# Eight attention units per turn in the loops of four engines instead of two

## The chip, the cores and the metric

The kernel runs on one core of one Trainium2 chip. The metric is the device time of one execution in microseconds (us), from the program's start to its end on that core. Of the kernel before, three timed runs gave 4246.54, 4248.99 and 4249.60 us; their median is 4248.99 us.

## The reference

The reference computes `x + attention(layernorm(x)) + experts(layernorm(x))` for x of shape (4, 2048, 512) in float32.

```python
def _L0_attn_ref(x, w_qkv, w_out, b_out, mask_logits):       # 16 heads of 32
    q, k, v = jnp.split(x @ w_qkv, 3, axis=-1)               # each to (B, H, S, dh)
    mask = jax.nn.sigmoid(mask_logits)
    q, k = _spectral_filter(q, mask), _spectral_filter(k, mask)   # rfft, times mask, irfft
    scores = jnp.einsum('bhqd,bhkd->bhqk', q, k) / math.sqrt(dh)
    attn = jax.nn.softmax(scores, axis=-1)
    out = jnp.einsum('bhqk,bhkd->bhqd', attn, v).transpose(0, 2, 1, 3).reshape(B, S, D)
    return out @ w_out + b_out
...
xn = _layernorm(x, axis=-1)
x = x + _L0_attn_ref(xn, ...) + _L0_ffn_ref(xn, ...)         # one of 8 experts, 100 tokens each
```

The change touches the softmax attention alone: scores, their row maxima, the exponentials, their sums, and the product with v.

## The kernel before, in words

`project` computes q, k, v and the gate; `route` handles the experts; `attend` is the attention; `finish_rows` multiplies by w_out and adds the parts. In time, attention takes the stretch from about 790 to 4035 us of the profile.

`attend` works through 64 units (`UNITS`). A unit is one chunk of 512 queries of one group of four heads of one batch; a group of four heads has 4 units (`CPB`), and there are 16 such groups (`QB`). A unit has 16 steps of 128 keys (`STEPS`), with 64 score matmuls, one per step and head.

Each engine has its own instruction stream, and semaphores order them:

- TensorE (`@block.tensor`, line 1214 on). The order of its work inside a unit is written out by hand as the string `ORDER`: S is one score matmul of the unit (L1254, three PSUM banks `ex` in rotation), G one group of two matmuls for the row maxima of the next unit (L846, two banks `mx` in rotation), V the four heads' product of one step with v (L1262; each in two matmuls of the trace), C the sum of the denominators of the unit before (L1273), T a transpose of the row maxima (L1238). From group EARLY on the G's belong to the next unit; the last eight G's of a unit belong to the one after it.
- ScalarE (`@block.scalar`) takes the exponential of each score tile (L1207), 64 in a unit, and copies the sums and denominators out of PSUM (L1178, L1184).
- VectorE (`@block.vector`) reduces each G to row maxima (`maxima`, L1090, 32 in a unit), then `row` (L1072); after the first group of the next unit `halves` writes the maxima as two float16 halves (L1079, L1081). Group 1 of a unit waits on TensorE until `halves` is done (semaphore `lo_made`).
- GpSimd (`@block.gpsimd`) adds the exponentials of nine steps up for the denominators (L1143), merges two more by DMA (L1125), and divides (L1117).
- SyncE issues the loads and stores. Its loop takes four units per turn.

A unit is written as a Python function and put into the program as many times as it is called. The loop of an engine (`Fori`) has two units in its body; one pair of units stands ahead of the loop, and on TensorE one more stands behind it. So TensorE's loop has 30 turns (L1321), and those of ScalarE (L1211), VectorE (L1099) and GpSimd (L1163) have 31. At the end of each turn stands one register update and one COMPARE_BRANCH, and at the head of the body the register operations that work out the semaphore values of the turn.

Of the kernel before, what the change touches and what calls it, by code (L numbers as in the profile page):

```python
# [850 lines left out]
def attend(nc, g):  # L851
# [31 lines left out]
    READ_SUMS_AT = 5  # L883
    CLOSE_AT = 22
    READ_DENOMINATORS_AT = CLOSE_AT + 0
    EARLY = 8
    LATE = 1

# [10 lines left out]
    with ExitStack() as ctx:  # L899
# [57 lines left out]
        with nc.Block() as block:  # L957
# [101 lines left out]
            @block.vector  # L1059
            def _(dve):  # L1060

                dve.sem_inc(mx_read, FREE_GR + GR)
                dve.sem_inc(inverted, 2)

                def invert(v):
                    dve.wait_ge(dense_in, v * (HQ * 16) + HQ * 16)
                    nc.vector.reciprocal(inv_dense[:, :], d_dense[:, :]).then_inc(inverted, 1)

                def row(v, u):

                    dve.wait_ge(mx_read, v * GR + (GR + FREE_GR))
                    nc.vector.tensor_reduce(out=row_max[:, :], in_=part[:, u, :].rearrange("p (r k) -> p r k", k=2),  # L1072
                                            op=ALU.max, axis=AX.X).then_inc(row_ready, 1)

                def halves(v, u):

                    turned = mx[(u * (GR + 1) + GR) % 2][0:HQ * QT, 0:P]
                    dve.wait_ge(row_turned, v + 1)
                    nc.vector.tensor_scalar(max_hi[:, u, :], turned, -1.0 / MSCALE, None, ALU.mult).then_inc(hi_made, 1)  # L1079
                    dve.wait_ge(hi_made, v + 1)  # L1080
                    nc.vector.scalar_tensor_tensor(out=max_lo[:, u, :], in0=turned, scalar=-1.0 / MSCALE, in1=max_hi[:, u, :],  # L1081
                                                   op0=ALU.mult, op1=ALU.subtract).then_inc(lo_made, 1)

                def maxima(v, u, before):

                    for n in range(GR):
                        if n == INVERT_AT and before:
                            invert(v - 2)
                        dve.wait_ge(mx_done, v * GR + (n + 1))
                        nc.vector.reduce_max(part[:, u, n:n + 1], mx[(u * (GR + 1) + n) % 2][:, :], AX.X).then_inc(mx_read, 1)  # L1090
                        if n == 0:
                            halves(v - 1, 1 - u)
                    row(v, u)

                row(0, 0)
                nc.vector.memset(ones[:, :], 1.0)
                nc.vector.memset(k_exp[KROWS:XROWS, CPB // 2:, :, :], MSCALE).then_inc(ones_set, 1)
                maxima(1, 1, False)
                with dve.Fori(1, UNITS // 2) as i:  # L1099
                    maxima(i * 2, 0, True)  # L1100
                    maxima(i * 2 + 1, 1, True)
                halves(UNITS - 1, 1)
                invert(UNITS - 2)
                invert(UNITS - 1)

            @block.gpsimd
            def _(pool):
                pool.sem_inc(on_pool, ADDS)
                nc.gpsimd.memset(k_exp[KROWS:XROWS, 0:CPB // 2, :, :], MSCALE).then_inc(ones_set, 1)
                pool.sem_inc(divided, 2)  # L1110

                def divide(v, v2, u):

                    pool.wait_ge(o_read, v + 3)
                    pool.wait_ge(inv_in, v * (HQ * 16) + HQ * 16)
                    pool.wait_ge(stored[u], v2 * 16 + 16)
                    nc.gpsimd.tensor_tensor(a_sb[:, u, :], o_sb[:, u, :], inv_sb[:, u, :], ALU.mult).then_inc(divided, 1)  # L1117

                def merge(v, j):

                    d = MERGED[j]
                    pool.wait_ge(p_ready, v * EXPS + (FREE_EX + HQ * (d + 2)))
                    pool.wait_ge(pv_done, v * STEPS + (FREE_PV + d + 1))
                    pool.sem_inc(merge_begun, 1)
                    pool.dma_start(probs[:, SLOT[d], :, :], probs[:, SLOT[d + 1], :, :], accum_op=ALU.add).then_inc(merged[j], 16)  # L1125

                def term(v, s):

                    if s in MERGED:
                        pool.wait_ge(merged[MERGED.index(s)], v * 16 + 16)  # L1130
                    else:
                        pool.wait_ge(p_ready, v * EXPS + (FREE_EX + HQ * (s + 1)))
                    return probs[:, SLOT[s], :, :]

                def add(v, u, n):

                    if n == 0:
                        pool.wait_ge(d_done, v + 1)
                        a = term(v, ADDED[0][1])
                    else:  # L1140
                        pool.wait_ge(on_pool, v * ADDS + (ADDS + n))
                        a = acc[:, u, :, :]
                    nc.gpsimd.tensor_tensor(acc[:, u, :, :], a, term(v, ADDED[n][0]), ALU.add).then_inc(on_pool, 1)  # L1143

                def unit(v, v2, u, before, settled):

                    add(v, u, 0)
                    add(v, u, 1)
                    if settled:
                        divide(v - 2, v2 - 1, u)  # L1150
                    merge(v, 0)
                    add(v, u, 2)
                    add(v, u, 3)
                    add(v, u, 4)
                    merge(v, 1)
                    add(v, u, 5)
                    add(v, u, 6)
                    add(v, u, 7)
                    add(v, u, 8)

                unit(0, 0, 0, False, False)
                unit(1, 0, 1, True, False)
                with pool.Fori(1, UNITS // 2) as i:  # L1163
                    unit(i * 2, i, 0, True, True)
                    unit(i * 2 + 1, i, 1, True, True)
                divide(UNITS - 2, UNITS // 2 - 1, 0)
                divide(UNITS - 1, UNITS // 2 - 1, 1)

            @block.scalar
            def _(act):  # L1170
# [15 lines left out]
                def unit(v, u, before):  # L1186
                    for s in range(STEPS):
                        for h in range(HQ):
                            n = HQ * s + h
                            if n == READ_SUMS_AT and before:  # L1190
                                read_o(v - 1, 1 - u)
                            if n == READ_DENOMINATORS_AT and before:
                                read_d(v - 1, 1 - u)
                            if h == 0:

                                at, back = slot_before(s)
                                act.wait_ge(pv_done, v * STEPS + (FREE_PV + at + 1 - back * STEPS))
                                if at in CLOSED:
                                    act.wait_ge(d_done, v + (3 - back))
                                elif at - 1 in MERGED:  # L1200
                                    if before or not back:
                                        act.wait_ge(merged[MERGED.index(at - 1)], v * 16 + 16 * (1 - back))
                                else:
                                    n_add = [at in terms for terms in ADDED].index(True)
                                    act.wait_ge(on_pool, v * ADDS + (ADDS * (1 - back) + n_add + 1))
                            act.wait_ge(ex_done, v * EXPS + (n + 1))
                            nc.scalar.activation(probs[:, SLOT[s], h, :], ex[position(n) % EXB][:, :], ACT.Exp, scale=SCALE).then_inc(p_ready, 1)  # L1207

                unit(0, 0, False)
                unit(1, 1, True)  # L1210
                with act.Fori(1, UNITS // 2) as i:  # L1211
                    unit(i * 2, 0, True)
                    unit(i * 2 + 1, 1, True)
                read_o(UNITS - 1, 1)
                read_d(UNITS - 1, 1)

# [1 line left out]
            def _(pe):  # L1218
# [88 lines left out]
                        elif work == "T" and after:  # L1307
                            turn_rows(v + 1, 1 - u)

                def pair(i, before=True, after=True):  # L1310
                    v = i * 2
                    unit(v, i, v // CPB, i, (v + 1) // CPB, (v + 2) // CPB, 0, before, True, after)
                    unit(v + 1, i, (v + 1) // CPB, i + 1, (v + 2) // CPB, (v + 3) // CPB, 1, True, after, after)

                max_group(1, 0, 0, 1, 0)
                turn_rows(0, 0)
                for n in range(1, EARLY):
                    max_group(1, 0, 0, 1, n)
                pe.wait_ge(ones_set, 2)
                pair(0, before=False)  # L1320
                with pe.Fori(1, UNITS // 2 - 1) as i:  # L1321
                    pair(i)
                pair(UNITS // 2 - 1, after=False)
                for s in range(STEPS - LATE, STEPS):
                    sums(UNITS - 1, 1, s)
                close(UNITS - 1, 1)
# [163 lines left out]
```

## Time and profile before

| | us |
|---|---|
| median of three runs | 4248.99 |
| the profiled execution, its own time | 4248.02 |
| its span, first to last instruction | 4246.3 |
| TensorE matmul busy in the span | 4014.1 (95%) |
| VectorE busy | 2828.3 (67%) |
| ScalarE busy | 2460.5 (58%) |
| GpSimd busy | 2914.2 (69%) |

The busy times are unions of the instructions of each engine. Register operations, branches and waits of an engine's sequencer are not counted as busy, but they have records of their own in the trace; a `q` behind an engine's name (ACTq, DVEq, PEldq) marks them. PEld is TensorE's weight load, and TensorE's sequencer records stand under it. Among the DMA queues of the page two are of kind "instruction": through them the engines' sequencers fetch program code.

### The profile page before, as it was taken

The numbers are of one execution on the slowest core, as the hardware profiler recorded it, in microseconds if no ns is written. First come the engines' busy times: TensorE is split into PE (matmuls) and PEld (weight loads), VectorE is DVE, ScalarE is ACT, GpSimd is POOL, SyncE is SP. The second block draws the span as 40 slices with busy tenths as digits, with TensorE's granted clock in tenths as the row PEclk, the third lists the DMA queues.
The fourth block names the chain that finished last, engine by engine and source line by source line (L and its number), as shares of the span: only waits on it lengthen the run. The fifth ranks groups of instructions, "written<-read, shape, count | busy, mean of one in ns | idle before, by whom it ended". The sixth has DMA issues, their size and how long they took to land. (4 is left out here: it accounts for less than half of the span.)

```text
span 4246.3 us, 76727 instructions
## 1 busy us (share of the span) xinstructions
PE 4014.1 (95%) x22852; PEld 1334.5 (31%) x22852; DVE 2828.3 (67%) x2936; ACT 2460.5 (58%) x4558; POOL 2914.2 (69%) x825
## 2 busy tenths in 40 slices
PE   5999995899999999999999999999999999999969
PEld 3444442222222222222222222222222222222224
DVE  4333336777777777777777777777777777777334
ACT  2222221476666666666666666666666666666711
POOL 0000001588888888888888888888888888888843
PEclk8999997899999999999999999999999999999989
DMA  3444433333343343433342433343333333333357
GB/s 115 141 135 133 141 123 97 79 78 90 81 98 84 90 97 83 98 81 94 80 101 69 109 80 95 80 100 81 94 84 90 80 90 87 95 84 88 65 206 276
DMA packets 289342, 432.26 MB, mean 102 GB/s; under 512 B 52320, under 2 KB 216672, under 8 KB 272512
## 3 DMA queue, kind: packets, MB, share of 16 engines
q1 hardware_dynamic: 256192, 259.45, 20.2%
q0 software_dynamic: 24320, 154.29, 17.3%
q10 hardware_dynamic: 8640, 16.78, 1.0%
q14 instruction: 167, 1.37, 0.1%
q8 instruction: 23, 0.38, 0.0%
HBM read 209.07 MB, written 102.83 MB: 73 GB/s over the span
## 5 line engine op out<-in xcount | busy, mean ns | idle before, releaser
L1090 DVE TENSOR_REDUCE part<-mx 128x1 f32<-128x1024 f32 x2016 | 2367.0, 1218 | 778.5 <-PE mx L846 775.4
L1207 ACT ACTIVATE probs<-ex 128x512 f32<-128x512 f32 x4096 | 2168.8, 606 | 765.1 <-PE ex L1254 688.7
L1143 POOL TENSOR_TENSOR acc<-acc,probs 128x2048 f32<-128x2048 f32 x512 | 2360.1, 4610 | 54.9 <-POOL acc L1143 39.3
L1254 PE MATMUL ex<-q_exp,k_exp 98*128 98x512 f16 x4096 | 1323.0, 382 | 41.0 <-ACT probs L1207 33.6
L846 PE MATMUL mx<-k_max,q_max 96*128 96x512 f16 x4096 | 1209.4, 381 | 20.2 <-DMA q_max<-qk_scratch 13.4
L1262 PE MATMUL o_ps<-probs,v_sb 128*32 128x512 f32 x8192 | 1077.0, 603 | 0.3 <-ACT o_sb L1178 0.2
L1254 PEld LDWEIGHTS ex<-q_exp,k_exp 98*128 98x128 f16 x4096 | 368.7, 96 | 1186.8 <-ACT probs L1207 836.3
L846 PEld LDWEIGHTS mx<-k_max,q_max 96*128 96x128 f16 x4096 | 369.0, 98 | 574.7 <-DVE part L1090 183.0
L1125 POOL DMA_DIRECT2D probs<-probs x128 | 111.4, 870 | 371.2 <-PE o_ps L1262 364.4
L202 POOL DMA_DIRECT2D xs<-in_L_attn_x x14 | 10.5, 750 | 482.9 <-PEq L457 482.5
L467 PE MATMUL mm<-xt,qk_w 128*128 128x512 f16 x1536 | 335.2, 380 | 0.0
L1143 POOL TENSOR_TENSOR acc<-probs 128x2048 f32<-128x2048 f32 x64 | 289.7, 4526 | 37.3 <-ACT probs L1207 37.3
L1262 PEld LDWEIGHTS o_ps<-probs,v_sb 128*32 128x32 f32 x8192 | 174.2, 108 | 391.2 <-ACT probs L1207 200.6
L1273 PE MATMUL ex<-probs,ones 128*32 128x512 f32 x2048 | 232.0, 593 | 0.0
L271 ACT ACTIVATE qk_out<-mm,w_inv 128x512 f16<-128x512 f32 x128 | 87.9, 687 | 243.1 <-PE mm L467 243.1
L345 DVE SCALAR_TENSOR_TENSOR qk_out<-mm,w_inv,qk_out 128x512 f16<-128x512 f32 x128 | 95.5, 746 | 196.5 <-ACT qk_out L271 196.5
L467 PEld LDWEIGHTS mm<-xt,qk_w 128*128 128x128 f16 x1536 | 149.2, 98 | 185.3 <-ACT v_out L280 5.9
L467 PE MATMUL mm<-v_w,xt 128*128 128x512 f16 x768 | 172.6, 386 | 24.5 <-DVE xt L318 24.5
L1419 PE MATMUL prod<-out_w,a_halves 128*128 128x512 f16 x768 | 168.1, 382 | 23.3 <-DVE a_halves L1430 23.3
L1184 ACT ACTIVATE d_sb<-ex 128x512 f32<-128x512 f32 x64 | 38.2, 597 | 258.7 <-PE ex L1273 258.7
L1406 POOL TENSOR_TENSOR base_in<-base_in,b_out_sb 128x2048 f32<-128x2048 f32 x16 | 73.4, 4591 | 100.3 <-DMA base_in<-base_scratch 100.3
L280 ACT ACTIVATE v_out<-mm 128x512 f32<-128x512 f32 x64 | 38.2, 597 | 158.7 <-PE mm L467 145.4
(151 smaller groups left out, 1173.2 us busy)
## 6 DMA issues: line engine op xcount, KB each, us to landing
probs<-probs POOLq DMA_DIRECT2D x128, 1024.0 KB, 7.0
qk_scratch<-qk_out SPq DMA_DIRECT2D x128, 256.0 KB, 2.1
q_max<-qk_scratch SPq DMA_DIRECT2D x192, 128.0 KB, 2.4
k_max<-qk_scratch SPq DMA_DIRECT2D x192, 128.0 KB, 2.5
k_exp<-qk_scratch SPq DMA_DIRECT2D x192, 128.0 KB, 3.0
q_exp<-qk_scratch SPq DMA_DIRECT2D x192, 128.0 KB, 2.5
xs<-in_L_attn_x POOLq DMA_DIRECT2D x16, 1024.0 KB, 6.4
v_scratch<-v_out SPq DMA_DIRECT2D x64, 256.0 KB, 2.3
```

Source lines behind the costliest of these rows:

```text
L271: nc.scalar.activation(qk_out[:, m % QK_RING, 0, :], mm[m % MM_RING][:, :], ACT.Copy, scale=w_inv[:, 2 + m // QUADS:3 + m // QUADS]).then_ ...
L345: nc.vector.scalar_tensor_tensor(out=qk_out[:, m % QK_RING, 1, :], in0=mm[m % MM_RING][:, :], scalar=w_inv[:, 2 + m // QUADS:3 + m // QUAD ...
L467: last = nc.tensor.matmul(mm[n % MM_RING][:, :], lhs(a, j), rhs(b, j), start=(j == k == 0), stop=(j == KB - 1 and k == len(PRODUCTS) - 1))
L846: last = nc.tensor.matmul(bank[:, k * CH:(k + 1) * CH], g["q_max"][:, u, h, j * P:(j + 1) * P], g["k_max"][:, h, 2 * half + k, :], start=T ...
L1090: nc.vector.reduce_max(part[:, u, n:n + 1], mx[(u * (GR + 1) + n) % 2][:, :], AX.X).then_inc(mx_read, 1)
L1125: pool.dma_start(probs[:, SLOT[d], :, :], probs[:, SLOT[d + 1], :, :], accum_op=ALU.add).then_inc(merged[j], 16)
L1143: nc.gpsimd.tensor_tensor(acc[:, u, :, :], a, term(v, ADDED[n][0]), ALU.add).then_inc(on_pool, 1)
L1207: nc.scalar.activation(probs[:, SLOT[s], h, :], ex[position(n) % EXB][:, :], ACT.Exp, scale=SCALE).then_inc(p_ready, 1)
L1254: nc.tensor.matmul(ex[position(n) % EXB][:, :], k_exp[:, s // TT, h, s % TT * P:(s % TT + 1) * P], q_exp[:, u, h, :], start=True, stop=Tru ...
L1262: last = nc.tensor.matmul(o_ps[h * DH:(h + 1) * DH, :], v_sb[:, s // TT, s % TT, h * DH:(h + 1) * DH], probs[:, SLOT[s], h, :], start=(s = ...
L1273: last = nc.tensor.matmul(d_ps[h * DH:(h + 1) * DH, :], ones[:, :], weights[:, h, :], start=(k == 0), stop=(k == len(terms) - 1))
L1419: last = nc.tensor.matmul(prod[t][:, :], a_halves[:, u, a, q, t * P:(t + 1) * P], out_w[:, b, q, :], start=(q == a == b == 0), stop=(q == ...
```

## The change

The constant `BODY = 8` is added. The four loops take eight units per turn; ahead of them stand eight units instead of two, and on TensorE eight behind the loop. So TensorE's loop has 6 turns, the three others 7. The units themselves, their order, their waits and their data are as before. SyncE's loop is untouched.

```diff
+    BODY = 8
...
-                maxima(1, 1, False)
-                with dve.Fori(1, UNITS // 2) as i:
-                    maxima(i * 2, 0, True)
-                    maxima(i * 2 + 1, 1, True)
+                for v in range(1, BODY):
+                    maxima(v, v % 2, v > 1)
+                with dve.Fori(1, UNITS // BODY) as i:
+                    for k in range(BODY):
+                        maxima(i * BODY + k, k % 2, True)
...
-                unit(0, 0, 0, False, False)
-                unit(1, 0, 1, True, False)
-                with pool.Fori(1, UNITS // 2) as i:
-                    unit(i * 2, i, 0, True, True)
-                    unit(i * 2 + 1, i, 1, True, True)
+                for v in range(BODY):
+                    unit(v, v // 2, v % 2, v > 0, v > 1)
+                with pool.Fori(1, UNITS // BODY) as i:
+                    for k in range(BODY):
+                        unit(i * BODY + k, i * (BODY // 2) + k // 2, k % 2, True, True)
...
-                unit(0, 0, False)
-                unit(1, 1, True)
-                with act.Fori(1, UNITS // 2) as i:
-                    unit(i * 2, 0, True)
-                    unit(i * 2 + 1, 1, True)
+                for v in range(BODY):
+                    unit(v, v % 2, v > 0)
+                with act.Fori(1, UNITS // BODY) as i:
+                    for k in range(BODY):
+                        unit(i * BODY + k, k % 2, True)
...
-                def pair(i, before=True, after=True):
-                    v = i * 2
-                    unit(v, i, v // CPB, i, (v + 1) // CPB, (v + 2) // CPB, 0, before, True, after)
-                    unit(v + 1, i, (v + 1) // CPB, i + 1, (v + 2) // CPB, (v + 3) // CPB, 1, True, after, after)
+                def units(i, first=False, last=False):
+
+                    pairs, quads = i * (BODY // 2), i * (BODY // CPB)
+                    for k in range(BODY):
+                        unit(i * BODY + k, pairs + k // 2, quads + k // CPB, pairs + (k + 1) // 2, quads + (k + 1) // CPB,
+                             quads + (k + 2) // CPB, k % 2, not first or k > 0, not last or k + 1 < BODY, not last or k + 2 < BODY)
...
-                pair(0, before=False)
-                with pe.Fori(1, UNITS // 2 - 1) as i:
-                    pair(i)
-                pair(UNITS // 2 - 1, after=False)
+                units(0, first=True)
+                with pe.Fori(1, UNITS // BODY - 1) as i:
+                    units(i)
+                units(UNITS // BODY - 1, last=True)
```

## Rows read from the trace of the kernel before

**Rows 1.** The page's head and the clock granted to TensorE in 40 slices.
```profile
span 4246.3 us, 76727 instructions
...
PEclk8999997899999999999999999999999999999989
```

**Rows 2.** Two stretches: us, busy PE, PEld, DVE, ACT, POOL, PEclk, DMA, GB/s.
```profile
800.00:990.00 190.00, 189.68 (x1110) 56.16 (x1107) 147.23 (x138) 132.62 (x251) 164.12 (x45) 1.00 0.35 80
1000.00:3900.00 2900.00, 2865.84 (x16956) 855.64 (x16955) 2188.20 (x2057) 1992.36 (x3772) 2499.94 (x686) 1.00 0.37 89
```

**Rows 3.** Waits of PE and of ACT, 1000 to 3900: us, times, longest.
```profile
PE ex L1254 <- ACT probs L1207: 27.5, 28, 1.4
...
ACT probs L1207 <- POOL acc L1143: 50.6, 26, 2.4
```

**Rows 4.** Timeline of PE around 1095: start, us, what [idle before].
```profile
1094.27 0.60 PE L1254 MATMUL ex<-q_exp,k_exp 98*128 98x512 f16 x2
...
1096.60 0.39 PE L1254 MATMUL ex<-q_exp,k_exp 98*128 98x512 f16 x1 [1.09 <-ACT probs L1207]
```

**Rows 5.** Timeline of ACT, the same place of two successive units.
```profile
1044.47 2.06 ACT L1207 ACTIVATE probs<-ex 128x512 f32<-128x512 f32 x4 [0.77 <-PE ex L1254]
...
1095.95 2.06 ACT L1207 ACTIVATE probs<-ex 128x512 f32<-128x512 f32 x4 [2.03 <-POOL acc L1143]
```

**Rows 6.** Timeline of PE, first matmuls of C in four units.
```profile
954.92 1.07 PE L1273 MATMUL ex<-acc,ones 128*32 128x512 f32 x8
...
1006.84 1.07 PE L1273 MATMUL ex<-acc,ones 128*32 128x512 f32 x8
...
1057.05 1.06 PE L1273 MATMUL ex<-acc,ones 128*32 128x512 f32 x8
...
3952.73 1.06 PE L1273 MATMUL ex<-acc,ones 128*32 128x512 f32 x8
```

**Rows 7.** ACT's loop line, 1090 to 1100: count, duration ns, first and last start.
```profile
L1211 ACTq COMPARE_BRANCH  x1: 45/45/45, 1093.0 to 1093.0; - x1
L1211 ACTq FUSED_REGOPS  x1: 59/59/59, 1095.7 to 1095.7; - x1
```

**Rows 8.** TensorE's loop line, 1090 to 1100.
```profile
L1321 PEldq COMPARE_BRANCH  x1: 207/207/207, 1092.8 to 1092.8; - x1
L1321 PEldq FUSED_REGOPS  x1: 50/50/50, 1093.1 to 1093.1; - x1
```

**Rows 9.** DMA queue of one stretch each: packets, MB, share of 16 engines (1093.1:1095.6; 1000:3900; 795:990).
```profile
q14 instruction: 1, 0.01, 0.8%
...
q14 instruction: 144, 1.18, 0.1%
...
q8 instruction: 10, 0.16, 0.3%
```

**Rows 10.** Register operations of the waits, ACT's line and DVE's, whole span.
```profile
L1206 ACTq ALU_OP  x3906: 35/35/35, 892.1 to 4030.4; - x196
...
L1089 DVEq ALU_OP  x1922: 40/40/45, 830.7 to 3974.8; - x193
```

**Rows 11.** VectorE's loop line, 1130 to 1140.
```profile
L1099 DVEq COMPARE_BRANCH  x1: 56/56/56, 1133.1 to 1133.1; - x1
L1099 DVEq FUSED_REGOPS  x1: 74/74/74, 1133.4 to 1133.4; - x1
```

**Rows 12.** Timelines of DVE and PE behind that branch.
```profile
1133.88 1.23 DVE L1090 TENSOR_REDUCE part<-mx 128x1 f32<-128x1024 f32 x1 [0.69 <-PE mx L846]
...
1135.33 0.28 DVE L1081 SCALAR_TENSOR_TENSOR max_lo<-mx,max_hi 16x128 f16<-16x128 f32 x1
...
1136.18 0.60 PE L846 MATMUL mx<-k_max,q_max 96*128 96x512 f16 x2
```

**Rows 13.** GpSimd's loop line, 1090 to 1100, and its timeline there.
```profile
L1163 POOLq COMPARE_BRANCH  x1: 45/45/45, 1095.8 to 1095.8; - x1
...
1091.15 9.15 POOL L1143 TENSOR_TENSOR acc<-acc,probs 128x2048 f32<-128x2048 f32 x2 [0.16 <-POOL acc L1143]
```

## The prediction

> **What bounds the kernel now.** I read the page's head and its slices, then the busy time by stretch, the waits of TensorE and ScalarE, and at last the timelines around one turn of the loops. The span is 4246.3 us, and from 1000 to 3900 us TensorE's matmuls are busy for 2865.84 of 2900 us at the full 2.4 GHz (granted clock 1.00) [rows 1, 2]. The reader is to see that the stage is a steady stream of TensorE work with 1.2% of holes, while DVE, ACT and POOL are busy 75, 69 and 86%. Nothing can be won but these holes, some 34 us in 2900.
>
> The waits tell of one kind: 28 waits of TensorE for an exponential, 27.5 us together, 1.4 at most [rows 3]. There are 28 to 29 loop turns in that stretch, so it is one per turn, and one per two units. The timeline of TensorE shows the place: its first two scores of a unit run at 1094.27, the third follows, and the fourth stands still for 1.09 us, since its bank is not read yet [rows 4]. The reader of the bank is late: in the unit before, whose start lies inside the loop body, ScalarE has 0.77 us of idle time ahead of its first exponential (1044.47); here it begins at 1095.95, 1.68 us after the first score, with 2.03 idle, 1.26 more [rows 4, 5]. The view puts this down to POOL (50.6 us, 26 times [rows 3]), but the add it names is an old one. The sequencer's records say what it is: ScalarE's COMPARE_BRANCH starts at 1093.0 and the next instruction of its stream, the first register operation of the body, at 1095.7 [rows 7]. That is a hole of 2.7 us. TensorE's own branch, 1092.8 to 1093.1, and VectorE's, 1133.1 to 1133.4, take 0.3 [rows 8, 11].
>
> Between ScalarE's branch and its next instruction there is one packet of 8 KB on an instruction queue; from 1000 to 3900 us that queue moves 144, five per turn [rows 9]. The other instruction queue, in packets of 16 KB, moves ten while TensorE passes its first four units, and none from 1000 to 3900. So I read: ScalarE's body does not stay in its instruction memory, and each branch back must fetch its target; TensorE's body of two units (5 packets, 80 KB) does stay. VectorE's stays too, by its 0.3 us.
>
> What a turn costs the whole: from one C to the next TensorE takes 50.21 us where no turn is between (1006.84 to 1057.05). From 1057.05 to 3952.73 there are 57 units and 29 turns: 2895.68 - 57 x 50.215 = 33.4 us, 1.15 each. The first turn (954.92 to 1006.84) cost 51.92 - 50.21 = 1.7 [rows 6]. Together 35.1 us for the 30 branches back that ScalarE takes.
>
> **What the change removes.** ScalarE branches back 6 times instead of 30 (its loop has 7 turns; the last falls through, and the way into a loop is no jump). 24 holes go. With the six that stay at 1.17 us each: 35.1 - 7.0 = 28.1 us less, if nothing else changes. Register operations per unit stay; they run ahead in the sequencers beside the engines' work and I put them at 0 (bounds -1 and +1 us over the stage, since TensorE shows no idle time for them in its stretch without branches, 189.68 of 190.00 [rows 2]).
>
> **What it adds: TensorE's turns.** The body grows from 80 KB to 320 KB. I don't know TensorE's memory, only that 80 KB stay. Over all 64 units all code is now streamed. That alone costs nothing: from 800 to 990 us TensorE passes code for the first time, ten packets come in, and it is busy for 189.68 of 190 us [rows 2, 9]; I take 0, at most the 0.3 us of that stretch, which over the 60 other units would be 5 us. At the branch back I take it that the target is gone. Its cost by ScalarE's case: 2.7 us from branch to next instruction. TensorE's packet takes longer: 0.3% of 16 engines over 195 us by 10 packets is 0.94 us, against 0.8% x 16 x 2.5 = 0.32 for ScalarE's [rows 9], so 0.6 more. Then some 0.4 us of register operations and the weight load until the first score (ScalarE: 0.26, from 1095.7 to 1095.95 [rows 5, 7]). So 3.7 us from the branch to the first score. The cover: TensorE's sequencer is ahead, with the branch at 1092.8 and the first score at 1094.27, thus 1.5 us [rows 4, 8]. Left 2.2 us per turn. It lies at the same moment as ScalarE's own hole, which ends at 1095.7, before TensorE's first score at 1096.5, so ScalarE's hole is hidden in it and the turn costs 2.2 us, not 2.2 + 1.17. TensorE branches back 5 times (6 turns): 11.0 us. Below: 1.17 per turn (target still there, ScalarE's hole alone, 5.9 us in all). Above: 6.9 per turn, if five packets of the eight-unit body must come one after another (2.2 + 5 x 0.94), 34 us in all. I take 2.2, since ScalarE goes on after one packet and fetches the next one later. Sixth: ScalarE alone at unit 56, where TensorE falls out of its loop, 1.2 us.
>
> **VectorE's turns.** Its body of two units has 64 reductions and 62 register operations for their waits (1922 / 31 [rows 10]), some 140 instructions with the rest; ScalarE's has 132 activations and 126 (3906 / 31), over 258, and does not stay. Four times VectorE's is over 500: it won't stay either. Its branch is at 1133.1, inside a unit of TensorE. With a hole of 2.7 us and 0.2 for the register operations the first reduction of the new turn starts at 1136.0 instead of 1133.88, 2.1 late; `halves`, done at 1135.61, is done at 1137.7. TensorE's second early group waits for it and starts at 1136.18 now, 0.5 us after it is free to [rows 12]. So 2.1 - 0.5 = 1.6 us of standing still for TensorE, and behind the waiting group stand scores, so ScalarE runs dry too. VectorE branches back 6 times: 9.6 us. These turns lie in units 6, 14, ... of TensorE's loop, never at TensorE's own turn, and don't overlap. Bounds: 0 (it stays) and 2.7 each (no cover), 16 us.
>
> **GpSimd's turns.** Its body probably falls out too. Its branch is at 1095.8, when its last add of a pair has just begun; the two adds run from 1091.15 to 1100.30 [rows 13]. A hole of 2.7 us ends at 1098.5, 1.8 us under that add. 0. Without that cover it would be 2.7 us of an engine that TensorE doesn't wait for in rows 3.
>
> **The rule.** That VectorE's and TensorE's targets are lost rests on ScalarE's hole alone [rows 7]. The Trainium skill, Runtime: NRT & Kernel Launch, section Instruction fetch mechanics, says that a taken branch whose target lies outside the blocks now held forces a fetch before execution goes on, that most engines hold 32 KiB (512 instructions) and TensorE 128 KiB, and that in a straight line the fetch is mostly hidden. By its sizes ScalarE's body of two units should have stayed; the trace does not agree, with a hole of 2.7 us at every turn. By them the eight-unit bodies of TensorE and VectorE fall out, as in my sum; the page gives no other time than it.
>
> **Sum.** Gone 35.1. Back: 11.0 + 1.2 + 9.6 + 0 = 21.8. Net -13.3 us, on the profiled execution's own 4248.0 us (span 4246.3 and 1.7 around it) 4234.7. That execution is 1.0 under the median of the runs, so 4235.7 against 4249.0, a ratio of 0.997.
>
> **Rivals.**
> (1) The longer bodies stay, or their fetches are hidden: no new hole, -28.1, 4220.9. For it: TensorE's 80 KB stay in silence. Against it: ScalarE's body, smaller than the new one of VectorE, does not. A half of it is possible, TensorE or VectorE alone without a hole: 4230 (11.0 - 5.9 less) or 4226 (9.6 less).
> (2) Slower: TensorE must refill more than one packet before it goes on. At 6.9 us per turn the five turns cost 34.5 instead of 11.0, and the time is 4235.7 + 23.5 = 4259. It turns the sign from 2.2 + 13.3 / 5 = 4.9 us of standstill per turn. For it: a stream that eats a packet each 20 us (10 in 195) has nothing behind the target; against it: ScalarE has the same, and went on after one packet, the others came at ease.
> (3) No change: the new standstills, longer than the 1.5 us that the clock stood through with 1.00 [rows 1, 2], bring TensorE down to 1.2 GHz for a few us each, or a second packet is awaited soon after a branch. 1.2 us more at each of the eleven would be all of the 13.3: 4249.
>
> **How the numbers follow.** Forecast 0.56; rival 1 with its halves 0.20; rival 2 0.12; rival 3 0.12. A measurement of this kernel can tell 0.2%, 8.5 us, from no change. Under 4240.5: the forecast's 0.56 but for 0.04 in which its terms come out dear, and rival 1's 0.20, thus 0.72. Over 4257.5: most of rival 2, 0.10. The rest 0.18. The forecast's own range is 4227 to 4243. The range goes down to rival 1's 4220 and up to 4252, which leaves out most of rival 2, and under 0.1 below.
>
> **What would show it.** Branch to next instruction on TensorE's loop line: 3.3 us at five turns (0.3 if rival 1, 7 or more if rival 2), and packets of 16 KB all through the attention. TensorE's idle time ahead of the first score of units 16, 24, 32, 40, 48: 2.2 us. VectorE's loop line: 2.7 us at six turns, with 1.6 us of TensorE idle ahead of a group of L846 for `max_lo`. ScalarE's loop line: 2.7 us, six times. From C to C 50.21 us in all other units; if that is longer, streaming is not free and I am wrong in the step I call 0. If TensorE's idle time falls to about 7 us, rival 1 holds.

## The result and the profile after

The changed kernel takes 4261.64 us (median of nine runs, 4256.29 to 4269.21), the kernel before 4247.79 us in nine runs beside it. The ratio is 1.0034, 95% interval 1.0024 to 1.0045. I had forecast 4235.7 us and a gain of 13.3; it is a loss of 13.9. The profiled execution took 4267.23 us, and what follows explains that one: 19.2 us more than the profiled execution of before.

The page of the changed kernel, its head, the clock by slices, and the two instruction queues:

```profile
span 4265.5 us, 74560 instructions
...
PEclk9999997899999999999999999999999999999989
...
q8 instruction: 183, 3.00, 0.3%
q14 instruction: 145, 1.19, 0.1%
```

The slices of PEclk hide what matters, as they did in [rows 1]: a few us of low clock in a slice of 107 us leave a 9. The packets don't: TensorE's queue moved 23 before and moves 183 now.

Waits of PE from 800 to 4040 us (us, times, longest), which answer to [rows 3]:

```profile
PE mx L846 <- DVE max_lo L1082: 15.7, 6, 3.4
PE ex L1256 <- issue: 13.5, 5, 3.3
PE ex L1256 <- ACT probs L1209: 3.9, 11, 1.3
```

The same view of the kernel before has this line:

```profile
PE ex L1254 <- ACT probs L1207: 33.3, 43, 1.5
```

Once per two units has become twelve times in all: six standstills at VectorE's turns, 15.7 us (I had 6 x 1.6 = 9.6), five at TensorE's own, 13.5 us (I had 11.0), and one of 1.3 at ScalarE's last turn; the other ten waits of the last line, 0.3 us each, lie in the last units. Those three kinds are the forecast's, and in number they are right. All waits come to 33.1 us, and in the kernel before to 33.3. What stands still doesn't make the kernel slower by 19.

The loop lines of VectorE, TensorE, ScalarE and GpSimd (count, ns, start), as in [rows 7, 8, 11, 13]:

```profile
L1101 DVEq COMPARE_BRANCH  x1: 62/62/62, 1943.2 to 1943.2; - x1
L1101 DVEq FUSED_REGOPS  x1: 74/74/74, 1947.2 to 1947.2; - x1
...
L1101 DVEq COMPARE_BRANCH  x1: 63/63/63, 2356.8 to 2356.8; - x1
L1101 DVEq FUSED_REGOPS  x1: 74/74/74, 2359.6 to 2359.6; - x1
...
L1325 PEldq COMPARE_BRANCH  x1: 3762/3762/3762, 2833.2 to 2833.2; - x1
L1325 PEldq FUSED_REGOPS  x1: 59/59/59, 2837.0 to 2837.0; - x1
...
L1213 ACTq COMPARE_BRANCH  x1: 45/45/45, 2833.4 to 2833.4; - x1
L1213 ACTq FUSED_REGOPS  x1: 59/59/59, 2836.4 to 2836.4; - x1
...
L1165 POOLq COMPARE_BRANCH  x1: 63/63/63, 1601.4 to 1601.4; - x1
L1165 POOLq FUSED_REGOPS  x1: 50/50/50, 1601.8 to 1601.8; - x1
```

VectorE's hole was 0.3 us and is now 4.1 in four of its six turns, 4.8 in one and 2.8 in the other. TensorE's is 3.7 to 3.8 where I had 3.3, and 4.5 in one of the five; on its line the wait lies inside the branch. ScalarE's is 2.9 to 3.1 and hidden under TensorE's, as forecast. GpSimd has none: from its branch to its next instruction it takes 0.3 us at every turn, so its body of 314 instructions stays, where I had it fall out.

The timeline of PE at three turns and the first matmuls of C in three units (start, us [idle before]), as in [rows 4, 6]:

```profile
1949.14 1.03 PE L846 MATMUL mx<-k_max,q_max 96*128 96x512 f16 x2 [2.72 <-DVE max_lo L1082]
...
2332.27 1.07 PE L1275 MATMUL ex<-acc,ones 128*32 128x512 f32 x8
...
2384.08 1.06 PE L1275 MATMUL ex<-acc,ones 128*32 128x512 f32 x8
...
2440.05 1.07 PE L1275 MATMUL ex<-acc,ones 128*32 128x512 f32 x8
...
2837.43 1.03 PE L1256 MATMUL ex<-q_exp,k_exp 98*128 98x512 f16 x2 [2.57 <-issue]
```

A pair of matmuls of L846 takes 0.60 us in [rows 12] and 1.03 here at 1949.14; the pair of scores at 2837.43 takes 1.03 and not 0.60 [rows 4]. From C to C it is 51.81 us across VectorE's turn at 2357, 1.6 over the 50.21 of a unit without a turn, for a standstill of 1.43. Across TensorE's turn at 2420 it is 55.97, 5.8 over, for a standstill of 2.56. Three us are gone that are no idle time.

The same by stretches (us, busy PE, PEld, DVE, ACT, POOL, PEclk, DMA, GB/s):

```profile
1949.00:1956.00 7.00, 6.86 (x20) 1.84 (x20) 3.76 (x4) 3.26 (x6) 6.84 (x2) 0.51 0.24 68
1956.00:1963.00 7.00, 7.00 (x42) 2.21 (x38) 4.58 (x4) 5.02 (x10) 5.69 (x2) 1.00 0.30 88
2357.00:2364.00 7.00, 5.55 (x33) 1.69 (x32) 3.53 (x5) 3.77 (x8) 6.84 (x3) 1.00 0.77 154
2837.00:2844.00 7.00, 6.57 (x21) 1.83 (x22) 1.75 (x2) 3.52 (x7) 3.68 (x1) 0.54 0.01 4
```

Here is the rest of the loss. Behind the standstills of 2.72 us (1949) and 2.57 us (2837) the granted clock is 0.51 and 0.54 for 7 us, which is 1.2 GHz for nearly the whole stretch: 20 matmuls instead of 42, while TensorE is busy throughout. Behind the one of 1.43 us (2360) it stays at 1.00. Of the ten standstills of 2.5 us and more, eight have such a stretch behind them, two of 3.4 us and six of 6.8 us in the clock's records. At half speed a stretch loses half its length, 1.7 or 3.4 us, 23.9 us together at most; the C to C times give 20.7.

The account of the profiled execution, from the C to C times over 50.215 us:

| | forecast | measured |
|---|---|---|
| ScalarE's 30 holes of before | -35.1 | -35.1 |
| ScalarE alone, one turn | +1.2 | +1.5 |
| VectorE's six turns: standstill | +9.6 | +15.7 |
| TensorE's five turns: standstill | +11.0 | +13.5 |
| start-up behind eleven standstills, about 0.16 each | 0 | +1.8 |
| clock behind them | 0 | +20.7 |
| the first eight units (50.48 us each, not 50.21) | 0 | +1.6 |
| sum | -13.3 | +19.7 |

The profiled execution is 5.6 us over the median of the nine runs, so at the median the clock's share is smaller than 20.7; how much of the 5.6 is clock no trace shows.

### The profile page after: what moved, and what is told of

It is laid out like the page before. It is cut to its first block and busy times, and to the rows that moved or that the text cites. A ratio compares the mean times of both kernels' runs of the same rounds, so it can differ in the third digit from the quotient of the medians.

```text
span 4265.5 us, 74560 instructions
## 1 busy us (share of the span) xinstructions
PE 4032.3 (95%) x22851; PEld 1334.2 (31%) x22852; DVE 2830.2 (66%) x2936; ACT 2462.6 (58%) x4558; POOL 2913.4 (68%) x825
## 5 line engine op out<-in xcount | busy, mean ns | idle before, releaser
L1256 PE MATMUL ex<-q_exp,k_exp 98*128 98x512 f16 x4096 | 1329.3, 384 | 25.4 <-issue 13.5
L846 PE MATMUL mx<-k_max,q_max 96*128 96x512 f16 x4096 | 1217.5, 383 | 35.8 <-DVE max_lo L1082 17.3
L846 PEld LDWEIGHTS mx<-k_max,q_max 96*128 96x128 f16 x4096 | 370.5, 98 | 599.2 <-DVE part L1091 182.9
L467 PE MATMUL mm<-v_w,xt 128*128 128x512 f16 x768 | 172.7, 386 | 24.4 <-DVE xt L318 24.4
```

What stands on the lines that cost most here:

```text
L467: last = nc.tensor.matmul(mm[n % MM_RING][:, :], lhs(a, j), rhs(b, j), start=(j == k == 0), stop=(j == KB - 1 and k == len(PRODUCTS) - 1))
L846: last = nc.tensor.matmul(bank[:, k * CH:(k + 1) * CH], g["q_max"][:, u, h, j * P:(j + 1) * P], g["k_max"][:, h, 2 * half + k, :], start=T ...
L1256: nc.tensor.matmul(ex[position(n) % EXB][:, :], k_exp[:, s // TT, h, s % TT * P:(s % TT + 1) * P], q_exp[:, u, h, :], start=True, stop=Tru ...
```

## The experiments

My theory after the result: the change removed what I said (A); VectorE's and TensorE's turns bring it back as standstill (B) and as clock (C); and VectorE's hole is 1.3 us longer than ScalarE's for a cause of its own (D). The rival: long bodies cost time everywhere, by their streaming or by GpSimd's turn.

### Each engine by itself

The four loops get a constant each; a loop has 8 or 2.

```diff
-    BODY = 8
+    ACT_BODY, DVE_BODY, POOL_BODY, PE_BODY = 8, 2, 8, 2     # act_pool8
+    ACT_BODY, DVE_BODY, POOL_BODY, PE_BODY = 8, 8, 8, 2     # act_pool_dve8
+    ACT_BODY, DVE_BODY, POOL_BODY, PE_BODY = 8, 2, 8, 8     # act_pool_pe8
```

> Eight units per turn on ScalarE and GpSimd alone; TensorE and VectorE keep two. Theory A (the loss comes from the new standstills of TensorE's and VectorE's turns and from the clock that falls behind them): 24 of ScalarE's 30 holes go and nothing comes back, 28 us faster than before, about 4220; granted clock 1.00 through the whole attention; TensorE idle 6 times by about 1 us. Theory B (streaming longer code costs time on every engine, or GpSimd's turn costs): the units outside the turns take longer than 50.21 us and the gain is below 15 us.

> As the run with ScalarE and GpSimd at eight, and VectorE at eight too; TensorE keeps two. Theory A: six holes of 4.1 us on VectorE's loop line, TensorE idle 2.7 us at each, and the granted clock at half for a while behind most of them (3 us more each): 6 x 5.5 = 33 us more than with VectorE at two, about 4253. If the clock falls only because two standstills follow each other 65 us apart, as they do in the changed kernel, the clock stays at 1.00 here and it is 6 x 2.8 = 17 us more, about 4237.

> ScalarE, GpSimd and TensorE at eight, VectorE keeps two. Theory A: five standstills of 2.5 us ahead of units 16 to 48 on TensorE, with the clock at half behind most: 5 x (5.1 - 1.2) = 20 us more than with TensorE at two, about 4240; instruction packets of 16 KB through the whole attention. The rival, that the clock needs two standstills near each other: 5 x (2.7 - 1.2) = 8 us more, about 4228.

Measured: 4222.67, 4246.09 and 4239.55 us, against 4247.36 before (ratios 0.9941, 0.9995 and 0.9982; intervals 0.9925 to 0.9956, 0.9986 to 1.0004, 0.9973 to 0.9992). Waits of PE from 800 to 3900 us, first with ScalarE and GpSimd alone at eight:

```profile
PE ex L1256 <- ACT probs L1209: 6.3, 6, 1.2
```

With VectorE too:

```profile
PE mx L846 <- DVE max_lo L1082: 15.1, 6, 2.8
PE ex L1256 <- ACT probs L1209: 6.7, 6, 1.4
```

With TensorE in VectorE's place:

```profile
PE ex L1256 <- issue: 14.4, 5, 3.1
PE ex L1256 <- ACT probs L1209: 1.0, 1, 1.0
```

Part A holds: 24.7 us faster, with six waits of some 1.05 us left. The forecast's step had 28.1; 1.6 of the difference are the first units with 50.48 us, and 1.8 stay open. The rival falls: outside the turns every unit from the ninth on takes 50.21 us, with TensorE streaming its code too. VectorE at eight costs 23.4 us more (I had expected 33), TensorE at eight 16.9 (expected 20). The sum 4222.7 + 23.4 + 16.9 = 4263.0 lies 1.4 us from the changed kernel's 4261.6, well inside the 13 us over which its runs spread, so the two add up and nothing else of that size is at work. The clock falls in each of the two kernels alone (behind five of VectorE's six turns, and behind all five of TensorE's), so it does not take two standstills near each other. In the same terms, over ScalarE's holes, the forecast had 9.6 for VectorE and 11.0 - 5.9 = 5.1 for TensorE.

### How the clock's price depends on the standstill

VectorE and TensorE at two, ScalarE and GpSimd at eight, and two or three more reductions on VectorE ahead of `halves`, in every second unit. They stand right behind VectorE's branch back, whose target stays (no hole on its loop line in either run), so no fetch makes TensorE wait there. Their results are used nowhere.

```diff
                         if n == 0:
+                            for j in range(2 if u == 0 and before else 0):     # 3 in idle3
+                                nc.vector.reduce_max(idle_out[:, j:j + 1], idle_in[:, :], AX.X)
                             halves(v - 1, 1 - u)
```

> For the clock alone. ScalarE and GpSimd at eight, the others at two, and ahead of the two float16 halves of every second unit VectorE does two more reductions of 1024 columns (their results are not used), 1.22 us each: VectorE is late by 2.4 us with no branch involved, TensorE stands still for about 1.9 us, 31 times. If only standstills of over 2.4 us make the clock fall, it stays at 1.00 here: 4222.7 + 31 x 1.9 = about 4282. If these do too, some 1.7 to 3.3 us more at each, about 4335 to 4385.

> As the run with two more reductions, but with three: VectorE late by 3.7 us, TensorE still for about 3.1 us, 31 times. If it is the length of TensorE's standstill, whatever its cause, that makes the clock fall, the clock is at half behind nearly all 31, 1.7 or 3.3 us each on top of 3.1: 4222.7 + 31 x (4.8 to 6.4) = about 4370 to 4420. If the fall comes with the fetching of code, the clock stays at 1.00: 4222.7 + 31 x 3.1 = 4319.

Measured: 4276.39 and 4350.22 us, one run each. Waits of PE from 800 to 3900 us with two, then with three:

```profile
PE mx L846 <- DVE max_lo L1085: 46.9, 30, 1.6
PE ex L1263 <- ACT probs L1216: 6.2, 6, 1.3
```

```profile
PE mx L846 <- DVE max_lo L1085: 80.7, 30, 2.7
PE ex L1263 <- ACT probs L1216: 6.1, 6, 1.1
```

The standstills are 1.56 and 2.69 us (I had put 1.9 and 3.1; each more reduction adds 1.13); the 31st of each run lies behind 3900. With 1.56 the clock falls once in 31 times: 4222.7 + 31 x 1.74 = 4276.6, which is the time. With 2.69 it falls at 22 of 31. Without the clock the time would be 4222.7 + 31 x 2.86 = 4311; the 39 us over that are the clock. That is less than the 4370 to 4420 that I expected, since nine stops passed without a fall and most of the others have the short stretch of 3.4 us. So the clock falls behind a standstill with no code fetched, and more often behind a longer one. Length alone doesn't decide it: 22 of 31 fall here at 2.69 us, 8 of 10 in the changed kernel, but all 13 of `pe4` below, at 2.1 to 2.9. In the profiles of `act_pool8` and `act_once` it even fell once each for 3.4 us, at 3971 and 3977, where TensorE had stood still for 0.3 us at a time at most. What decides it, the runs leave open. A fall that comes only at times fits the changed kernel's runs, which spread over 13 us where before's spread over 5: a fall more or less is 1.7 or 3.4 us, and the granted clock of a whole run goes from 0.980 in the fastest to 0.976 in one of the slowest.

### Which bodies stay

```diff
+    ACT_BODY, DVE_BODY, POOL_BODY, PE_BODY = 8, 4, 8, 2     # dve4
+    ACT_BODY, DVE_BODY, POOL_BODY, PE_BODY = 8, 2, 8, 4     # pe4
```

> ScalarE and GpSimd at eight units per turn, TensorE at two, VectorE at four: about 284 instructions in its body. ScalarE's body of 332 was fetched anew at each turn, VectorE's of 142 and SyncE's of 244 were not. If the bound is a size between 244 and 332 with 284 under it: no hole on VectorE's loop line and the time of the version with VectorE at two, 4222.7. If it is over the bound: 15 branches back, each with a hole of 4.1 us (2.8 in some), TensorE idle 2.7, and the clock at half behind most: 15 x 4 to 15 x 5.5 = 60 to 83 us more, 4283 to 4305.

> ScalarE and GpSimd at eight units per turn, VectorE at two, TensorE at four: a body of 160 KB by the packets. If TensorE keeps less than that, each of its 13 branches back has a standstill of 2.5 to 3 us with the clock at half behind it, 4.5 us each less ScalarE's 1.2 at six of them: some 55 us more than 4222.7, about 4275. If 160 KB stay, 4222.7.

Measured: 4305.19 us (ratio 1.0139, 1.0123 to 1.0154) and 4272.08 us (1.0063, 1.0047 to 1.0078). In `dve4` VectorE's loop line shows the hole again:

```profile
L1101 DVEq COMPARE_BRANCH  x1: 63/63/63, 1750.8 to 1750.8; - x1
L1101 DVEq FUSED_REGOPS  x1: 74/74/74, 1754.9 to 1754.9; - x1
```

4.1 us in twelve of its 14 turns, 5.7 in the first and 2.8 in one. So VectorE's 282 instructions don't stay, where SyncE's 244 do. A turn is dearer here, 82.5 / 14 = 5.9 us against 23.4 / 6 = 3.9 at eight, because TensorE waits a second time behind most turns and the clock stays down longer, 6.8 us behind ten of the turns, where VectorE at eight has 3.4 behind four and 6.8 behind one. The second wait, and VectorE's timeline at one of them:

```profile
PE mx L846 <- DVE part L1091: 14.7, 12, 3.2
...
1550.11 3.58 DVE L1091 TENSOR_REDUCE part<-mx 128x1 f32<-128x1024 f32 x3 [2.26 <-PE mx L846]
```

The view names TensorE for VectorE's 2.26 us. But VectorE's next packet starts at 1548.36, and the reduction begins 1.8 us later, as the first instruction of a turn begins 1.8 us behind the start of its packet; it is so at 13 of the 14 turns. This is a second fetch waited for, the other cause that rival 3 named. In `pe4`, waits of PE from 800 to 3900 and its code packets from 1000 to 3900:

```profile
PE ex L1256 <- issue: 30.9, 13, 2.9
```

```profile
q8 instruction: 181, 2.97, 0.4%
```

All 13 branches back stand still (2.1 to 2.9 us), and the clock falls behind each. TensorE keeps 80 KB and not 160. The Trainium skill's Runtime: NRT & Kernel Launch, section Instruction fetch mechanics, gives TensorE 128 KiB and most engines 512 instructions. TensorE's case agrees (80 stay, 160 don't), and so does GpSimd's, whose 314 stay. VectorE's doesn't: 282 instructions, well under 512, are fetched anew in `dve4`, as were ScalarE's 332 in the kernel before. So no single count of instructions parts the bodies that stay from those that don't, and why GpSimd's does is open.

### VectorE's longer hole

In the changed kernel the packet that VectorE waits for starts 2.27 us after the branch in four turns, 2.92 in one and 0.99 in one; ScalarE's in the kernel before starts at 0.9 to 1.6. Queues in short windows: first from 1943.2 to 1945.4, then 1945.4 to 1945.9, then from 2357.8 to 2358.1 at the turn with the short hole, where from 2356.9 to 2357.8 there is no packet at all (packets, MB, share of 16 engines):

```profile
q0 software_dynamic: 47, 0.39, 87.8%
...
q0 software_dynamic: 16, 0.13, 131.3%
q14 instruction: 1, 0.01, 4.0%
...
q14 instruction: 1, 0.01, 7.4%
```

q0 carries GpSimd's merges (`probs<-probs`, 1 MB). At 1943 one has just begun on all 16 engines and the code packet comes behind; at 2357 it begins 0.8 us later after the branch and the packet slips in ahead. The next two kernels issue that merge one add later, without and with VectorE at eight.

```diff
                     add(v, u, 4)
-                    merge(v, 1)
                     add(v, u, 5)
+                    merge(v, 1)
```

> Control. ScalarE and GpSimd at eight, VectorE and TensorE at two, and GpSimd's second merge by DMA of each unit issued one add later. It should cost nothing: 4222.7. If a slot is freed too late by it, each unit gets longer than 50.21 us.

> The same merge moved, with VectorE at eight too. In five of six of VectorE's turns its code packet starts 2.27 us after the branch, behind the merge's 1 MB that has just begun on the 16 DMA engines; in the sixth, where the merge begins 0.7 us later, it starts at 1.0. If the merge's packets are what the fetch waits for: all six holes 2.8 us instead of 4.1, TensorE idle 1.45 us instead of 2.73, and the clock stays up mostly: control + 6 x 1.6 = 9.6 us, about 4232, against 23 us more with the merge where it was. If VectorE's fetch is slow by itself: 4.1 us and 4246 as before.

Measured: 4228.16 and 4237.46 us (ratios 0.9953 and 0.9977; intervals 0.9937 to 0.9968 and 0.9967 to 0.9986). In the second, VectorE's loop line, its packet from 1936.3 to 1937.5, and the waits of PE from 800 to 3900:

```profile
L1101 DVEq COMPARE_BRANCH  x1: 63/63/63, 1936.3 to 1936.3; - x1
L1101 DVEq FUSED_REGOPS  x1: 74/74/74, 1939.1 to 1939.1; - x1
```

```profile
q14 instruction: 1, 0.01, 1.6%
```

```profile
PE ex L1256 <- ACT probs L1209: 9.3, 6, 1.7
PE mx L846 <- DVE max_lo L1082: 9.0, 6, 1.7
```

All six holes are 2.8 to 3.1 us, the standstills 1.4 to 1.7, and VectorE at eight costs 9.3 us over its control instead of 23.4. That this is just the 9.6 of my sum is in part luck: in the two profiles VectorE's turns cost 11.5 us with one fall of the clock, and ScalarE's turns 1.8 less than in the control, with two falls instead of three. Part D is shown: the fetch waits behind the merge's packets. My expectation for the control was missed, 4228.2 and not 4222.7. Its waits of PE from 800 to 3900 say where:

```profile
PE ex L1256 <- ACT probs L1209: 9.6, 6, 1.8
```

All units outside the turns still take 50.21 us, but ScalarE's six holes grew from 2.5 to 2.8 us to 3.1 to 3.4, and the clock fell behind three of them. The merge now ends 0.2 us ahead of ScalarE's branch, and transfers of q1, loads among them, come behind it. Queue q1 in `late_merge8` from 2402.6, the branch, to 2404.4:

```profile
q1 hardware_dynamic: 454, 0.43, 99.4%
```

ScalarE's code packet starts 1.2 to 1.8 us after the branch here and 0.9 to 1.2 in `act_pool8`, where q1 fills 31.7% of the engines in the same 1.8 us at 2400.3. So it stands behind q1's packets as VectorE's stood behind q0's; that is read from the traces, and no run moved those transfers to try it.

### The constants, and a version that gains

```diff
+    ACT_BODY, DVE_BODY, POOL_BODY, PE_BODY = 64, 2, 2, 2     # act_flat: no loop on ScalarE
```

> ScalarE without any loop, all 64 units one behind the other with constants in their waits; the other engines as before, two units per turn. Theory A: all 30 holes go, 35 us faster than before, about 4213, the clock at 1.00. The rival, that a unit with constants in its waits is slower (the first units of the changed kernel take 50.48 us and not 50.21, and they have constants on every engine): if ScalarE's waits do it, 62 x 0.27 = 17 us come back, about 4230; if TensorE's do it, nothing.

Measured: 4229.28 us (0.9957, 0.9943 to 0.9970). No hole is left, yet every unit takes 50.48 us (some 62 x 0.26 = 16 us back).

```diff
-                with act.Fori(1, UNITS // ACT_BODY) as i:
-                    for k in range(ACT_BODY):
-                        unit(i * ACT_BODY + k, k % 2, True)
+                with act.Fori(1, 2) as i:                        # act_once, two units ahead
+                    for k in range(UNITS - 2):
+                        unit(i * 2 + k, k % 2, True)
...
+                with act.Fori(0, 2) as i:                        # act30, four units ahead
+                    for k in range(30):
+                        unit(i * 30 + (k + 4), k % 2, True)
```

> ScalarE has two units ahead and then 62 in one body that runs once, so its waits take their values from registers, as in the kernel before, and it never branches back; all other engines as before, two units per turn. If it is the constants in ScalarE's waits that made its version without a loop slower by 0.26 us in each unit, this one takes 50.21 us in every unit from the third on: all 30 holes go, 35 us faster than before, about 4213. If it is the length of the straight code, it stays at 50.48 and 4229.

> ScalarE has four units ahead and then a body of 30 that runs twice, one branch back in all; the other engines as before, two units per turn. The version whose body of 62 ran once came out without register operations, with constants in its waits, so it did not tell the two causes of 50.48 us per unit apart; here the values come from registers. If the constants cost the time: 50.21 us per unit from the fifth on, one hole, 4247.3 - 35.1 + 1.2 + some 0.5 for two more units with constants = 4214. If the straight code itself costs it: about 4230.

`act_once` took 4229.90 us (0.9958, 0.9944 to 0.9972) and decided nothing: a loop with one turn comes out with constants, and it is `act_flat` again. `act30` took 4213.57 us (0.9920, 0.9906 to 0.9933), 33.6 us faster than before, the fastest of all versions. ScalarE's wait line for the scores in `act_flat`, 1300 to 2300 us:

```profile
L1208 ACTq EVENT_SEMAPHORE  x316: 38/38/38, 1301.6 to 2298.5; - x158
```

The same line in `act30`, and its waits of PE from 800 to 3900:

```profile
L1208 ACTq ALU_OP  x1255: 35/35/35, 1300.3 to 2299.9; - x180
L1208 ACTq FUSED_REGOPS  x20: 37/37/37, 1343.1 to 2297.1; - x20
```

```profile
PE ex L1256 <- ACT probs L1209: 0.9, 1, 0.9
```

The timeline of PE in `act30`, first matmuls of C:

```profile
1106.16 1.06 PE L1275 MATMUL ex<-acc,ones 128*32 128x512 f32 x8
...
1156.37 1.07 PE L1275 MATMUL ex<-acc,ones 128*32 128x512 f32 x8
```

50.21 us from C to C, one hole in the whole attention, and 30 units of straight code in the body. So it is the constants in ScalarE's waits and not the straight code: with them it has 316 separate wait instructions in 1000 us, 16 per unit, where the other form works the values out in registers ahead of time. The units ahead of the loops, which have constants too, take the same 50.48 us. Why a separate wait delays an exponential was not pursued further.

## Why the prediction was wrong, point by point

- **What bounds the kernel, and ScalarE's hole.** Right, and the runs confirm the size: `act30` with one turn gains 33.6 us of the 35.1 - 1.2.
- **What the change removes.** Right in kind: 24.7 measured against 28.1. The term "register operations 0", with bounds of 1 us, missed the units ahead of the loop, 1.6 us.
- **Streaming free.** Right: 50.21 us in the units between turns, with a packet of 16 KB each 20 us.
- **TensorE's turns.** The target is gone, five times; 2.5 to 2.6 us of standstill instead of 2.2, and 3.3 once, since the hole is 3.7 to 3.8 and not 3.3. ScalarE's hole is hidden in it. The packet takes 1.0 to 1.4 us where I had 0.94, and at the dearest turn it starts only 1.9 us after the branch.
- **VectorE's turns.** Right in number and place, wrong in size: 2.6 us on average instead of 1.6. The step "with a hole of 2.7 us" took ScalarE's hole for another engine. A fetch is a DMA packet, and VectorE's branch falls on the start of the merge.
- **GpSimd's turns.** The 0 is right, the way to it was luck: "Its body probably falls out too" is wrong, with 0.3 us from branch to next instruction, so the cover under the add was never needed.
- **The clock.** The step that failed. Its price, 20.7 us of the profiled execution, stood only in rival 3, as "a few us each", with a chance of 0.12 shared with another cause. The sum went by idle time alone. [Rows 1, 2] showed the clock at 1.00 through standstills up to 1.5 us, and my forecast had five of 2.2, longer than anything that the rows covered. To price those at 0 was to read past the end of the evidence. What the runs showed in place of that 0: half clock for 3.4 or 6.8 us behind eight of the ten standstills of 2.5 us and more. Rival 3's own arithmetic ended at no change, since it gave 1.2 us to each of eleven; it is 1.9.
- **Rival 2** named more than 4.9 us per TensorE turn as the point of the sign. The C to C times give 4.9 (24.4 / 5), but by another mechanism: TensorE goes on after one packet, and 10 of the 24.4 are clock. **Rival 1** is out, all eleven holes are there.
- The range ended at 4252, the forecast's own at 4243. With the clock in the sum (eleven times 1.9) and VectorE's turns at 2.6, it would have been 4235.7 + 21 + 6 = 4263. That this meets the median of 4261.6 is in part chance: the 1.9 is of an execution 5.6 us over the median, and TensorE's 2.5 us more and the first units' 1.6 are not in it.

## What to carry to other kernels

A loop's turn leaves no hole while its body stays in the engine's instruction memory, and here one of 2.4 to 5.7 us when it doesn't; look for the distance from COMPARE_BRANCH to the next instruction, engine by engine, and lengthen only the bodies that already pay it. A standstill of the matmul engine in a dense stretch costs its own length and, seldom at 1.5 us and mostly at 2.1 to 3.4 in these runs, 1.7 or 3.4 us more by half clock, so one long stop can be dearer than several short ones: 30 stops of 1.0 us cost 35 us, and eleven of 1.4 to 3.4 us cost 52. A price read on one engine's turn is not another's: it hangs on what is on the DMA engines at the branch. An unrolled body also changes the form of its waits; keep register values where constants turn into instructions of their own.

## What the runs showed of the hardware

- The granted clock fell to half behind 1 of 31 standstills of 1.56 us (`idle2`), 3 of 6 of 1.5 to 1.8 (`late_merge8`), 3 of 12 of 1.4 to 1.7 (`late_merge_dve8`), 22 of 31 of 2.69 (`idle3`), 13 of 13 of 2.1 to 2.9 that came with a branch back of TensorE (`pe4`), in stretches of 3.4 or 6.8 us.
- A code fetch stands in line with data: 8 KB that land in 0.3 us start 2.27 us after the branch behind a 1 MB merge and 1.0 without it.
- VectorE fetches a body of 282 instructions anew at each turn (`dve4`), and ScalarE one of 332; SyncE keeps 244 and GpSimd 314.
